# Eight fewer identity turns ahead of the own tile, and a tail shared out among VectorE, ScalarE and GpSimd, in an eight-core RWKV and coupled-FFN kernel

### Which function is being tuned?

```python
xn = layernorm(x)
# RWKV branch
xx = shift(xn)                                   # previous token
k, v, r = [(xn * mix + xx * (1 - mix)) @ W for mix, W in (k, v, r)]
s = (sigmoid(r) * wkv(time_decay, time_first, k, v)) @ Wo      # wkv: a scan over the tokens
# coupled FFN branch
gf = global_net(mean over tokens of xn)          # per batch
out = xn
for _ in range(3):
    tf = coupling_net(out)                       # 256 -> 256 -> 128 -> 64 -> 1, gelu, sigmoid
    coupling = 0.1 + adaptive_range * (0.7 * gf + 0.3 * tf - 0.5) * 2
    out = out + coupling * twist(out)            # the halves change places, with signs
return x + s * silu(out)
```

### What does the change do?

The turns of the identity ahead of the own tile are written out one by one, 20 + 6 + 6 + 4 = 36, each 128x128 into the first columns of the two banks in turn, instead of loops of 4 each, 24 + 4 + 8 + 8 = 44. Of the last cycle the factor `signed` is formed on ScalarE with an activation, behind the load of the Silu table, instead of on VectorE between the two last products `y` (which thus both stand ahead of the turn, with nothing between). Of the three last sums two (the whole of half 0, and the first 256 columns of half 1) go to GpSimd, behind its update; each piece has a semaphore of its own. Nine fillers instead of eleven stand ahead of the output product.

```diff
--- before.py
+++ after.py
@@ -269,7 +269,6 @@
         s_gate = sem("gate_done")
         s_proj = sem("out_projected")
         s_z = sem("gated_done")
-        s_add = sem("sum_done")
         s_out = sem("out_stored")
         s_wt = sem("turned_weights_ready")
         s_tproj = sem("turned_hidden_projected")
@@ -285,6 +284,7 @@
         s_vc = [sem(f"own_v_{i}_stored") for i in range(M)]
         s_st = [sem(f"state_{i}_done") for i in range(M)]
         s_signed = [sem(f"signed_coupling_{i}_done") for i in range(CYCLES)]
+        s_add = [sem(f"sum_{i}_done") for i in range(3)]
         s_hstore = [sem(f"hidden_{i}_stored") for i in range(M)]
         s_tstore = [sem(f"turned_hidden_{i}_stored") for i in range(M)]
 
@@ -392,6 +392,11 @@
         def turned_hidden_copy(q, copy, m):
             q.wait_ge(s_tproj, m + 1)
             copy(hidden_t[:, m, :], ps[:, TURNED_PAIR + m, :]).then_inc(s_tstore[m], 1)
+
+        def summed(q, E, m, a, b, piece):
+            q.wait_ge(s_xo, 16)
+            q.wait_ge(s_z, piece + 1)
+            E.tensor_tensor(gate[:, m, a:b], gate[:, m, a:b], x_own[:, m, a:b], ALU.add).then_inc(s_add[piece], 1)
 
         def source_copy(q, copy, m):
             q.wait_ge(s_xt, m + 1)
@@ -429,10 +434,10 @@
             sp.wait_ge(s_rown, M)
             sp.dma_start(x_own, x_own_t.rearrange("(m p) t -> p m t", p=P)).then_inc(s_xo, 16)
 
-            sp.wait_ge(s_add, 1)
+            sp.wait_ge(s_add[0], 1)
             sp.dma_start(out_chunks[0], gate[:, 0, :]).then_inc(s_out, 16)
             for h in range(2):
-                sp.wait_ge(s_add, 2 + h)
+                sp.wait_ge(s_add[1 + h], 1)
                 sp.dma_start(out_chunks[1, :, h * HALF:(h + 1) * HALF], gate[:, 1, h * HALF:(h + 1) * HALF]
                              ).then_inc(s_out, 16)
             sp.wait_ge(s_out, 16 * 3)
@@ -539,6 +544,8 @@
             denominator(pool, G)
             token_numerator(pool, G)
             update(pool, G, 2, 1)
+            summed(pool, G, 0, 0, TN, 0)
+            summed(pool, G, 1, 0, HALF, 1)
 
         @block.scalar
         def _(act):
@@ -812,6 +819,7 @@
             gelu3(2)
             tanh_logit(2)
             S.preload_act_table(ACT.Silu)
+            signed_factor(2)
             silu(0)
             silu(1)
 
@@ -1050,11 +1058,6 @@
                 dve.wait_ge(s_gate, m + 1)
                 dve.wait_ge(s_proj, proj)
                 V.tensor_tensor(gate[:, m, a:b], ps[:, bank, a:b], gate[:, m, a:b], ALU.mult).then_inc(s_z, 1)
-
-            def summed(m, a, b, count):
-                dve.wait_ge(s_xo, 16)
-                dve.wait_ge(s_z, count)
-                V.tensor_tensor(gate[:, m, a:b], gate[:, m, a:b], x_own[:, m, a:b], ALU.add).then_inc(s_add, 1)
 
             own_stats(0)
             own_stats(1)
@@ -1169,16 +1172,13 @@
             r_over_den()
             numerator(1)
             received(0)
-            signed_factor(2)
             received(1)
             turn(dve, V, 2)
             update(dve, V, 2, 0)
             gated(0, 0, TN, OUT_BANKS[0], 1)
-            summed(0, 0, TN, 1)
             gated(1, 0, HALF, OUT_BANKS[1], 2)
-            summed(1, 0, HALF, 2)
             gated(1, HALF, TN, OUT_BANKS[2], 3)
-            summed(1, HALF, TN, 3)
+            summed(dve, V, 1, HALF, TN, 2)
 
         @block.tensor
         def _(pe):
@@ -1186,10 +1186,8 @@
             pe.wait_ge(s_ident, 1)
 
             def warm_up(times):
-                with pe.Fori(0, times):
-                    for m in range(M):
-                        for k in range(SUB // 2):
-                            nc.tensor.transpose(ps[:, T_PAIR[0] + m, k * P:(k + 1) * P], ident[:, :], ident[:, :])
+                for i in range(times):
+                    nc.tensor.transpose(ps[:, T_PAIR[0] + i % M, 0:P], ident[:, :], ident[:, :])
 
             def light(times, bank):
 
@@ -1316,13 +1314,13 @@
                     last.then_inc(s_proj, 1)
 
 
+            warm_up(20)
+            pe.wait_ge(s_mv, 2)
             warm_up(6)
-            pe.wait_ge(s_mv, 2)
-            warm_up(1)
             pe.wait_ge(s_mv, 4)
-            warm_up(2)
+            warm_up(6)
             pe.wait_ge(s_mv, 5)
-            warm_up(2)
+            warm_up(4)
             turn_own()
             turn_edges()
             layer1(0, 0)
@@ -1498,7 +1496,7 @@
             pe.wait_ge(s_g3, 3)
             logits(2)
             pe.wait_ge(s_wvd, 13)
-            light(11, OUT_BANKS[0])
+            light(9, OUT_BANKS[0])
             out_product(0, 0, 0, TN, OUT_BANKS[0])
             pe.wait_ge(s_wvd, 14)
             out_product(0, 1, 0, HALF, OUT_BANKS[1])
```

### What does the profiler show before the change?

The page is one execution under the profiler, slowest core; times in us unless marked ns, Lnnn a source line. Parts: engine busy times, 40 slices in busy tenths (PEclk is TensorE's granted clock), DMA queues, the critical chain, the costliest instruction groups (busy, mean ns, idle before and its releaser), DMA issues.

```text
span 106.7 us, 1481 instructions; the slowest of 8 cores (105.8 to 106.7 us)
## 1 busy us (share of the span) xinstructions
PE 99.3 (93%) x357; PEld 53.8 (50%) x357; DVE 90.8 (85%) x231; ACT 81.1 (76%) x144; POOL 47.7 (45%) x66
## 2 busy tenths in 40 slices
PE   3999899999999999999999999999999999999900
PEld 3999466555556545564534444434444444456600
DVE  0480998999989999998863999998999999999781
ACT  3130957498998999989934999989999999977220
POOL 3249007499699149963080017017290099000510
PEclk9999999999999999999999999999999999999999
DMA  1889998994000000000000000000000000005013
GB/s 4 271 215 308 293 301 179 310 324 139 5 0 0 0 3 0 0 0 0 3 6 0 0 0 0 0 0 0 0 0 0 0 0 0 0 6 193 6 54 143
DMA packets 6792, 7.37 MB, mean 69 GB/s; under 512 B 816, under 2 KB 5632, under 8 KB 6784
## 3 DMA queue, kind: packets, MB, share of 16 engines
q1 hardware_dynamic: 6608, 7.24, 22.1%
q10 hardware_dynamic: 176, 0.04, 0.4%
HBM read 6.76 MB, written 0.52 MB: 68 GB/s over the span
## 4 chain that ended last, share of the span: by engine, by line
PE 67%; DVE 16%; issue 12%; ACT 2%; POOL 1%; DVEq 0%; POOLq 0%; ACTq 0%
PE ps L1231 41%; PE ps L1192 7%; PE ps L1225 6%; DVE weight L1006 4%; PE ps L1264 3%; PE ps L1278 3%; DVE prev_v L1019 2%; PE ps L1198 2%; DVE h L1052 1%; DVE turned L364 1%; PE ps L1291 1%; PE ps L1284 1%; DVE prev_v L1047 1%; DVE prev_v L1036 1%; DVE prev_v L1031 1%
## 5 line engine op out<-in xcount | busy, mean ns | idle before, releaser
L1231 PE MATMUL ps<-mixed,w_kvr 128*128 128x512 f32 x72 | 33.0, 594 | 0.0
L1231 PE MATMUL ps<-x_all,w_kvr 128*128 128x512 f32 x64 | 28.7, 595 | 0.0
L1231 PEld LDWEIGHTS ps<-x_all,w_kvr 128*128 128x128 f32 x64 | 11.9, 190 | 14.6 <-issue 14.0
L1231 PEld LDWEIGHTS ps<-mixed,w_kvr 128*128 128x128 f32 x72 | 12.7, 190 | 11.5 <-issue 11.5
L825 DVE BATCH_NORM_STATS2 stats<-x_all 128x6 f32<-128x256 f32 x32 | 11.8, 411 | 4.2 <-DMA x_all<-x 4.2
L498 POOL TENSOR_SCALAR xn_stage<-x_all,neg_mean,rstd 128x256 f32<-128x256 f32 x24 | 13.0, 554 | 2.5 <-issue 1.1
L586 ACT ACTIVATE weight<-ps,one_minus 128x512 f32<-128x512 f32 x14 | 9.5, 687 | 1.7 <-PE ps L1225 1.7
L894 DVE SCALAR_TENSOR_TENSOR mixed<-ps,vecs,weight 128x512 f32<-128x512 f32 x14 | 10.3, 746 | 0.3 <-ACT weight L586 0.3
L369 POOL TENSOR_TENSOR state<-state,turned 128x512 f32<-128x512 f32 x3 | 5.2, 1746 | 11.7 <-DVE turned L364 11.7
L659 ACT ACTIVATE weight<-weight,neg_o 128x512 f32<-128x512 f32 x14 | 10.0, 716 | 0.1
L591 ACT ACTIVATE prev_v<-ps,one_minus 128x512 f32<-128x512 f32 x14 | 9.5, 686 | 0.5 <-PE ps L1225 0.5
(11 more groups left out here) (146 smaller groups left out, 171.5 us busy)
## 6 DMA issues: line engine op xcount, KB each, us to landing
x_all<-x SPq DMA_DIRECT2D x7, 512.0 KB, 11.8
x_all<-x SPq DMA_DIRECT2D x2, 256.0 KB, 3.6
x_all<-x_own_t SPq DMA_DIRECT2D x1, 512.0 KB, 4.0
w_c<-cn_w SPq DMA_DIRECT2D x1, 256.0 KB, 5.0
w_kvr<-wk_t SPq DMA_DIRECT2D x1, 256.0 KB, 7.9
w_kvr<-wv_t SPq DMA_DIRECT2D x1, 256.0 KB, 9.0
r_tanh<-distance_in SPq DMA_DIRECT2D x1, 256.0 KB, 9.0
w_kvr<-wr_t SPq DMA_DIRECT2D x1, 256.0 KB, 5.9
```

Source lines behind the costliest of these rows:

```text
L1231: last = mm(ps[:, pair + m, :], w[:, k, m * P:(m + 1) * P], src[:, k, :], start=(k == 0), stop=(k == M - 1))
```

### What were the times without the change?

| | before |
|---|---|
| median of 3 runs | 108.50 us (108.47 to 108.52) |
| the profiled execution's own time | 108.61 us |
| span of the profiled execution, slowest core | 106.7 us (cores 105.8 to 106.7) |
| TensorE matmul busy | 99.3 us, 93% |
| VectorE busy | 90.8 us, 85% |
| ScalarE busy | 81.1 us, 76% |
| GpSimd busy | 47.7 us, 45% |
| chain that ended last | TensorE 67%, VectorE 16%, issue 12%, ScalarE 2%, GpSimd 1% |

### What was predicted before the run?

Two places decide the time: the start, with identity turns ahead of the own tile, and the tail's one chain through VectorE, ScalarE and the stores. -0.9 + 1.0 gives about +0.1 us: 108.6 us, range 107.8 to 109.4.

### What happened to the run time?

About level: a run takes 0.39% more time than it did.

The changed kernel is slower by 0.39%: the ratio to the kernel before is 1.0039, 95% interval 1.0024 to 1.0054, or +0.42 us (0.26 to 0.59) on 108.5 us. Its median over six runs, 125.4 us, says nothing of the change, since in four of them two cores ran at a granted clock of 0.83; the ratio is of the four runs without such cores (108.8 to 109.1 us), and the profile after is read on core 5, whose clock was 0.98.

The account below looks back on a forecast made before the run.

Parts of the forecast that it names:

- The start, -0.9 us: TensorE's identity turns ahead of the own tile: eight quick turns fewer, 0.87 us, so about -0.9 us.
- The start's gain travels to the end: Between 11.2 and 73 us the chain is nearly all TensorE without data waits, so the start's -0.9 us should carry on.
- The factor, +0.7 us on the turn: Tail, ScalarE behind the Silu table load: factor takes 0.6 us, ends about 99.4, turn begins 0.7 us later than 98.69.
- GpSimd's two sums: Tail: wide sum starts at 102.8, half-wide follows, ending 104.6 to 105.4; last store +1.0 us, between +0.6 and +1.5.
- VectorE's own last sum: Tail on VectorE: it ends near 104.5 us as before, because a sum leaves its queue.
- A store issue at 0.6 us: Tail, SyncE: stores issue in order, some 0.6 us each, the last at about 105.5 instead of 104.6 us.
- The prediction's way to the faster side: GpSimd's sums at quick rate, last store only 0.5 us later, start's 0.9 us whole: 108.1 us; chance of faster 0.38.

### Why was the prediction right in its direction and its mechanisms, with one term too small and one row misread?

The prediction was 108.6 us, 0.1 us slower, from -0.9 us at the start and +1.0 in the tail; the kernel came out 0.42 us slower (0.26 to 0.59), about 108.95 us, inside the range of 107.8 to 109.4.

**The main cause.** The last coupling factor was put on ScalarE behind the Silu table load, and the chain that sets the end waits for that factor. VectorE, with both last products done, stood idle 1.30 us until ScalarE had loaded the table (1.28 us) and formed the factor (0.81 us). With these two instructions exchanged and nothing else, the ratio to the kernel before went from 1.0039 to 0.9943: 1.0 us (0.8 to 1.3), more than the whole loss. The Trainium skill, "ScalarE: Activation LUTs", section "What ACT_TABLE_LOAD costs", gives a load as a real instruction of about 1283 ns; the trace agrees, 1.28 us and serial with what stands behind it. The same section of the Trainium skill adds a drain of about 1380 ns, 2.66 us in all for a switch of sets; the trace differs and decides: the tanh ended at 96.28 us, the load began at 96.30 and the factor at 97.60, so the load cost the queue 1.3 us and no drain is seen.

**The start, -0.9 us: right.** The prediction read that the own tile was ready at 7.9 us while TensorE took it at 9.5, behind 44 identity turns, and that eight quick ones of 0.11 us each would go. With the start alone changed the kernel was 0.80 us faster (0.53 to 1.06). Writing the same 44 turns out without loops gave 1.0000, so the count does it. What was not foreseen is that on half the cores of the profiled execution 36 turns already end before the tile is ready, so the gain is near its limit.

**The start's gain travels to the end: right.** Between the first layer's matmul and the tail TensorE had no wait for data, and the tanh of the last cycle began 1.06 us earlier on core 5 after the change (95.59 for 96.65), as its first layer had (10.05 for 11.12).

**The factor, +0.7 us on the turn: the mis-sized term.** The prediction put the factor itself at 0.6 us; it took 0.81 us, and the turn came 0.92 us later against the table load. The number was to be had: the same form, an activation of 128x512 from SBUF with scale and bias as columns, ran once in the kernel before as well, in the first cycle, there too right behind a table load (timeline of ScalarE, core 2):

```profile
58.59 1.28 ACT L768 ACT_TABLE_LOAD   x1
59.88 0.81 ACT L636 ACTIVATE signed<-tanh_l,alpha,scales 128x512 f32<-128x512 f32 x1
```

The same page of the Trainium skill says in that section that an activation with immediate operands takes 186 ns + 0.833 ns an element and each column operand some 93 ns more; by it this one would be an estimated 0.80 us, and the trace agrees with its 0.81.

**GpSimd's two sums, ending between 104.6 and 105.4 with the last store 1.0 us later: right in kind.** They took 1.27 and 0.93 us. Counted from the table load's begin, as if it still stood at 97.47 us, they ended at 105.24, and VectorE's own last sum at 104.66, near 104.5 as foretold; that bought nothing, since the stores are issued in order and the middle one waited for GpSimd. The last store was issued 1.10 us later than before (8.20 us behind the load's begin for 7.10) and its issue ended 1.20 us later (8.64 for 7.44); of the 1.20, 0.92 is the factor and 0.28 the sums. Leaving two fillers out ahead of the output product is off the chain, since that product was done 0.7 us before VectorE took it up.

**A store issue at 0.6 us: misread.** The prediction took it from the row of 1.20 us for two stores. In that row the second store waited for the last sum; the issues themselves took 0.34 and 0.33 us (core 2 of the kernel before; durations in ns, min/median/max, then the first and the last start):

```profile
L436 SPq DMA_DIRECT2D out<-h x2: 332/338/344, 103.7 to 104.6; - x2
```

After the change, on core 5, the last issue began 0.39 us behind the middle one. So this term was some 0.2 us too large, and by luck it made up for most of the 0.2 us by which the factor was too small.

**How much of the time the sums are** stays less sure than the factor: the traces say 0.35 us from the turn to the end, and with all sums put back on VectorE the time fell by 0.13 us, give or take 0.2.

**The sum.** The timed start, -0.80 us, and the traces' +0.92 for the factor and +0.35 for the sums make +0.47; measured +0.42. (The timed runs alone, -0.80 for the start, +1.1 for the factor and +0.13 for the sums, are steps from one kernel to the next, so they add up to +0.43 by construction and prove nothing.) The direction was in part luck: a forecast of +0.1 us was the difference of two terms of about 1 us, and an error of a tenth or two in either would have turned its sign. The prediction's way to the faster side, 108.1 us, was that GpSimd's sums run at their quick rate and the last store comes only 0.5 us later. The wide sum did run near that rate (1.27 us, where GpSimd's forms of that size took 1.1 to 2.2), and the last store was still 1.1 us later, because the factor alone put the turn back by 0.92 us, more than the start's 0.80.

### What carries over to other kernels?

When work moves to an engine that is idle, ask what stands ahead of it in that engine's queue: a table load put there early because it was free becomes a step of the chain as soon as a producer of the chain is placed behind it. Put the producer first and the load into the gap that follows, and take the producer's duration on the new engine from a row of the same form, not from a similar one. And where stores leave in order, splitting the last sums between a quick and a slow engine can end with the slow one, as it did here.

### What did the runs show of the hardware?

The time at which TensorE's turns become quick differs between the cores of one execution. In the kernel before, the 44 identity turns lasted 6.89 us on core 4 and 7.85 us on core 2, with the same start, and the spans of these two follow (105.8 and 106.7 us). From the chain that ended last, core 4:

```profile
1.83 6.89 PE ps L1192 x44
```

The row of granted clock does not show it. Core 5 of the kernel before, windows (us, PE busy (instructions), PEld busy (instructions), granted clock, DMA share, GB/s):

```profile
3.00:4.00 1.00, 1.00 (x7) 1.00 (x6) 1.00 1.12 330
...
8.00:9.00 1.00, 1.00 (x12) 1.00 (x11) 1.00 0.96 319
```

The granted clock reads 1.00 in both, which is the 2.4 GHz level, though the same turns pass at nearly twice the rate in the second (12 for 7 in a microsecond), so at the start the rate has to be read from the turns; TensorE had by the second window been busy without a gap since 1.83 us. What a fixed number of turns costs at the start thus varied by a microsecond from core to core here, and the slowest core sets the time.
